# Gated cross-attention and FP4 feed-forward: a new order of the start, rounding sums in PSUM, and layer norm on ScalarE

**Profiler page.** How to read it: one execution, slowest core, us unless ns; L and a number is a source line. 1 busy time by engine, 2 the same in 40 slices (tenths; PEclk the granted TensorE clock), 3 DMA queues, 4 the chain that set the end, 5 groups by cost and what they waited for, 6 DMA issues and landing times.

```text
span 928.0 us, 11506 instructions
## 1 busy us (share of the span) xinstructions
PE 877.2 (95%) x4253; PEld 451.1 (49%) x4253; DVE 712.5 (77%) x1094; ACT 327.6 (35%) x595; POOL 333.2 (36%) x278
## 2 busy tenths in 40 slices
PE   7889947987999999999999999999999999999997
PEld 3555513643455445544554455445544464444442
DVE  6996899759787779677968797778777877777742
ACT  3356413562234233432343233422442234233220
POOL 4374353423433233233333333333333333333320
PEclk9999978998999999999999999999999999999999
DMA  9613011023322333242223222322222222242222
GB/s 323 219 62 109 1 32 40 12 48 82 101 55 54 95 60 54 43 100 55 55 54 99 54 54 55 100 54 54 55 54 51 49 55 44 55 70 57 55 44 65
DMA packets 141361, 64.45 MB, mean 69 GB/s; under 512 B 126447, under 2 KB 126455, under 8 KB 141305
## 3 DMA queue, kind: packets, MB, share of 16 engines
q1 hardware_dynamic: 141305, 63.73, 29.1%
HBM read 22.76 MB, written 8.39 MB: 34 GB/s over the span
## 4 chain that ended last, share of the span: by engine, by line
PE 81%; DVE 10%; issue 5%; ACT 2%; POOL 1%; DMA 1%; SPq 0%; DVEq 0%; POOLq 0%; ACTq 0%
PE bank L1302 52%; PE bank L1402 24%; PE bank L1378 3%; PE bank L1296 1%; DVE arena L928 1%; DVE arena L930 1%; DVE valo L878 1%; PE bank L1308 1%; DMA arena<-in_L_ffn_w_gate_dram 1%; POOL arena L454 1%; DVE xn L978 1%; DVE h_parts L881 1%; DVE stats L966 1%; ACT wgu_lo L613 0%; DVE xwork L930 0%
## 5 line engine op out<-in xcount | busy, mean ns | idle before, releaser
L1302 PE MATMUL bank<-wgu_hi,x_T 128*128 128x512 f16 (+1 forms) x1536 | 444.2, 363 | 5.7 <-DVE ring L1103 5.7
L1302 PE MATMUL bank<-wgu_lo,x_T 128*128 128x512 f16 (+1 forms) x768 | 279.2, 364 | 0.0
L1402 PE MATMUL bank<-wd,arena 128*128 128x512 f16 x1056 | 236.8, 381 | 5.9 <-DVE ring L1073 5.9
L1302 PEld LDWEIGHTS bank<-wgu_hi,x_T 128*128 128x128 f16 x1536 | 151.1, 98 | 163.8 <-issue 7.7
L1402 PEld LDWEIGHTS bank<-wd,arena 128*128 128x128 f16 x1056 | 103.5, 98 | 131.4 <-issue 9.1
L454 POOL TENSOR_TENSOR arena<-arena,h_s 128x1024 f32<-128x1024 f32 x64 | 88.9, 1390 | 142.2 <-issue 106.8
L454 POOL TENSOR_TENSOR arena<-arena,h_r 128x1024 f32<-128x1024 f32 (+1 forms) x60 | 92.7, 1545 | 129.9 <-DVE h_r L883 129.9
L683 ACT ACTIVATE arena<-bank,scal 128x512 f32<-128x512 f32 (+1 forms) x96 | 62.5, 651 | 213.8 <-PE bank L1302 213.8
L1302 PEld LDWEIGHTS bank<-wgu_lo,x_T 128*128 128x128 f16 x768 | 75.5, 98 | 80.6 <-issue 7.1
L454 POOL TENSOR_TENSOR xwork<-xwork,x_s 128x512 f32<-128x512 f32 x32 | 34.8, 1088 | 200.5 <-DVE xwork L930 200.5
L1049 DVE SCALAR_TENSOR_TENSOR arena<-arena,scal,bank 128x512 f32<-128x512 f32 (+1 forms) x90 | 62.1, 690 | 53.1 <-PE bank L1302 49.6
(11 more groups left out here) (136 smaller groups left out, 902.3 us busy)
## 6 DMA issues: line engine op xcount, KB each, us to landing
ring<-in_x_dram SPq DMA_DIRECT2D x8, 1024.0 KB, 5.0
out_dram<-ring SPq DMA_DIRECT2D x32, 256.0 KB, 2.0
arena<-in_L_ffn_w_down_dram SPq DMA_DIRECT2D x4, 704.0 KB, 4.4
arena<-in_L_ffn_w_gate_dram SPq DMA_DIRECT2D x5, 512.0 KB, 10.8
arena<-in_L_ffn_w_up_dram SPq DMA_DIRECT2D x5, 512.0 KB, 10.1
ring<-in_L_xattn_Wk_dram SPq DMA_DIRECT2D x4, 256.0 KB, 5.4
ring<-in_L_xattn_Wq_dram SPq DMA_DIRECT2D x4, 256.0 KB, 6.3
wd<-in_ctx_dram SPq DMA_DIRECT2D x1, 1024.0 KB
```

The source lines that it names most:

```text
L1302: ended = e.matmul(at, l, r, start=(i == 0), stop=(i == len(terms) - 1))
L1402: ended = e.matmul(down_ps[:, :], l, r, start=(k == 0 and i == 0), stop=(k == KH - 1 and i == 2))
```

**Old kernel.**

| | before |
|---|---|
| median of 3 runs | 933.63 us (928.69 to 934.36) |
| profiled execution | 929.75 us, span 928.0 us |
| TensorE busy | 877.2 us, 95% |
| VectorE busy | 712.5 us, 77% |
| ScalarE busy | 327.6 us, 35% |
| GpSimd busy | 333.2 us, 36% |
| mean granted TensorE clock | 0.982 |

**Computes.**

```python
def _layernorm(x, eps=1e-05):
    m = mean(x, axis=-1); v = var(x, axis=-1)
    return (x - m) / sqrt(v + eps)

def xattn(k, v, q, Wk, Wv, bv, Wq, bq, Wo, bo):     # k = v = ctx (8, 77, 512)
    kp = einsum('bsd,ed->bse', k, Wk)
    vp = einsum('bsd,ed->bse', v, Wv) + bv
    qp = einsum('bsd,ed->bse', q, Wq) + bq
    probs = softmax(einsum('bqd,bkd->bqk', qp, kp) / sqrt(512))
    return einsum('bqd,ed->bqe', einsum('bqk,bkd->bqd', probs, vp), Wo) + bo

def fp4_quant_dequant(x):                           # blocks of 16 along the last dimension
    scale = maximum(max(abs(xb)) / 6.0, 1e-12)
    idx = searchsorted(_MID, abs(xb / scale))
    return _GRID[idx] * sign(xb) * scale            # grid 0 .5 1 1.5 2 3 4 6

def ffn(x, w_gate, w_up, w_down):                   # (1408, 512) twice, (512, 1408)
    h = silu(fp4(x) @ fp4(w_gate).T) * (fp4(x) @ fp4(w_up).T)
    return fp4(h) @ fp4(w_down).T

x = x + tanh(g_xattn) * xattn(ctx, ctx, _layernorm(x), ...)   # x (8, 512, 512)
x = x + tanh(g_ffn) * ffn(_layernorm(x), ...)
```

**Patch.** The order of calls in all five programs is new up to tile 3: attention work stands between the transposes and the subtractions of each weight pair, and the first gate and up products stand inside the loop over the pairs. Weight transposes use two PSUM banks (2 and 3) in place of three (2, 3, 4); banks 6 and 7 hold the intermediate sum of the rounding of the gate and up weights, which was in SBUF. Layer norm is applied by ScalarE as scale and bias, with the bias (minus mean times rstd) made by GpSimd. The down products of tile 1 and of the tile before the last use bank 6. TensorE begins with 10 small matmuls. Excerpts of the diff:

```diff
+    WARM = 10
...
+        banks = ctx.enter_context(nc.psum_tensor("banks", [P, 8 * BANK], F32))
+        bank = [banks[:, i * BANK:(i + 1) * BANK] for i in range(8)]
+        sum_ps = banks[:, 6 * BANK:8 * BANK]
+        def down_at(t):
+            return 6 if t in (1, NT - 2) else 4
...
         def gu_bank(n):
-            return (2, 3, 4)[n % 3]
+            return (2, 3)[n % 2]
...
             def ln1(b):
                 w.wait_ge(ln1_mv, b + 1)
                 e.tensor_scalar(mv1[:, :, 1], mv1[:, :, 1], LN_EPS, None, ALU.add).then_inc(*step())
+                e.tensor_scalar(shift1[:, :], mv1[:, :, 0], -1.0, None, ALU.mult).then_inc(*step())
                 w.wait_ge(pool_step, step.n)
-                e.tensor_tensor(rstd1[:, :], mv1[:, :, 1], neg_half[:, :], ALU.pow).then_inc(ln1_rstd, 1)
+                e.tensor_tensor(rstd1[:, :], mv1[:, :, 1], neg_half[:, :], ALU.pow).then_inc(*step())
+                w.wait_ge(pool_step, step.n)
+                e.tensor_tensor(shift1[:, :], shift1[:, :], rstd1[:, :], ALU.mult).then_inc(ln1_rstd, 1)
...
+            def x_apply(t):
+                w.wait_ge(x_rstd, t + 1)
+                if t > 0:
+                    w.wait_ge(xq_made, t)
+                e.activation(x_v, x_tile(t), ACT.Identity, bias=shift2[:, :], scale=rstd2[:, :]).then_inc(x_norm, 1)
...
-            def round_negated(v, square):
-
-                e.scalar_tensor_tensor(v, square, FLOOR, v, ALU.add, ALU.add).then_inc(*step())
+            def round_negated(v, square, between=None):
+
+                between = v if between is None else between
+                e.scalar_tensor_tensor(between, square, FLOOR, v, ALU.add, ALU.add).then_inc(*step())
                 w.wait_ge(dve_step, step.n)
-                return e.scalar_tensor_tensor(v, square, FLOOR, v, ALU.add, ALU.subtract)
+                return e.scalar_tensor_tensor(v, square, FLOOR, between, ALU.add, ALU.subtract)
 
             def gu_round(j):
                 w.wait_ge(gu_c, j + 1)
-                round_negated(chunk(j)[0], wide_c(j)).then_inc(gu_neg, 1)
+                if j > 0:
+                    w.wait_ge(gu_neg, j)
+                round_negated(chunk(j)[0], wide_c(j), sum_ps).then_inc(gu_neg, 1)
...
             def x_scales(t):
                 if t > 0:
                     w.wait_ge(xq_made, t)
-                w.wait_ge(x_rstd, t + 1)
-                e.tensor_scalar(x_v, x_tile(t), mv2[:, 0:1], rstd2[:, 0:1], ALU.subtract, ALU.mult).then_inc(*step())
-                w.wait_ge(dve_step, step.n)
+                w.wait_ge(x_norm, t + 1)
                 block_tops(x_v, x_s[:, :])
```

VectorE's program from the scales of the eighth pair on:

```diff
-            ln1_apply(0)
+            gu_scales(7)
             gu_round(2)
+            gu_scales(8)
             gu_round(3)
-            gu_scales(7)
+            gu_scales(9)
+            gu_scales(10)
             gu_round(4)
-            gu_scales(8)
-            gu_round(5)
-            gu_scales(9)
-            gu_round(6)
-            gu_scales(10)
             scale_bo()
+            for j in range(5, NPAIR):
+                gu_round(j)
+            value_row()
             softmax(0)
-            gu_round(7)
+            down_tops(0)
+            value_rows(0)
             sums(0)
-            value_row()
-            gu_round(8)
-            value_rows(0)
-            gu_round(9)
-            for i in range(TILES):
-                values(0, i)
+            down_tops(1)
+            ln1_stats(1)
+            values(0, 0)
             x_stats(0)
```

More of the change, by code:

```diff
@@ L180, in build, with down_ps @@
         bo_rows = h_parts[:, :].bitcast(F32)[:, 2 * NDB:2 * NDB + D]
-        bank = [ctx.enter_context(nc.psum_tensor(f"bank{i}", [P, BANK], F32)) for i in range(8)]
-        down_ps, att_ps = bank[4], bank[5]
+        banks = ctx.enter_context(nc.psum_tensor("banks", [P, 8 * BANK], F32))
+        bank = [banks[:, i * BANK:(i + 1) * BANK] for i in range(8)]
+        sum_ps = banks[:, 6 * BANK:8 * BANK]
+        att_ps = bank[5]
+        def down_at(t):
+            return 6 if t in (1, NT - 2) else 4
+        def down_ps(t):
+            return bank[down_at(t)]
         pairs = []
@@ L233, in rows_of @@
             return min(P, ROWS - r * P)
-        turns = [("bias", 0)] + [("ctx", r) for r in range(CT)] + [("bqk", 0), ("gu_top", 0), ("gu_pow", 0)]
-        turns += [("wo", r) for r in range(KD)] + [("xn", i) for i in range(TILES)] + [("d_top", 0), ("d_pow", 0)]
+        first = [("bias", 0)] + [("ctx", r) for r in range(CT)] + [("bqk", 0), ("gu_top", 0), ("gu_pow", 0)]
+        first += [("wo", r) for r in range(KD)]
+        turns = [("d_top", 0), ("d_pow", 0)]
         for t in range(NT):
@@ L247, in build @@
         turn_bank = {name: (6, 7)[n % 2] for n, name in enumerate(turns)}
+        turn_bank |= {name: (2, 3)[n % 2] for n, name in enumerate(first)}
+        turn_bank |= {("xn", i): 4 for i in range(TILES)}
         def gu_bank(n):
-            return (2, 3, 4)[n % 3]
+            return (2, 3)[n % 2]
         def down_bank(r, g):
@@ L264, in value_bank @@
         def value_bank(b, i):
-            return (5, 6, 7, 5)[i] if b == 0 else 4 if b == 1 and i == 2 else 5
+            return (5, 4)[i % 2] if b == 0 else (5, 7, 4, 5)[i] if b == 1 else 5
         loads = {}
@@ L298, in build @@
             sem(n) for n in ("gu_top", "gu_pow", "p_ready", "d_top", "d_pow", "d_ready", "d_rec", "d_neg"))
[L299 to L300 removed]
+        ln1_mv, top_made, score_in, rden_made, x1_made = (
+            sem(n) for n in ("ln1_mv", "top_made", "score_in", "rden_made", "x1_made"))
         x_mv, x_rec, x_div, x_rounded, x_lo, h_made, x2_made = (
@@ L522, in pool_program @@
             gu_divide(5)
+            gu_divide(6)
             gu_times(0)
-            gu_divide(6)
             gu_times(1)
[L526 to L537, removed]
+            for j in range(2, 6):
+                gu_divide(j + 5)
+                gu_times(j)
+            for j in range(6, NPAIR):
+                gu_times(j)
+            ln1(1)
             x_stats(0)
-            gu_times(10)
             x_times(0)
@@ L641, in down_low, with ln1_apply @@
                            by_k(bank[down_bank(r, g)][:, 0:len(ks) * P], len(ks))).then_inc(d_lo, 1)
+            def ln1_apply(b):
+                w.wait_ge(ln1_rstd, b + 1)
+                if b > 0:
+                    w.wait_ge(xn_turned, TILES * b)
+                if b == 1:
+                    w.wait_ge(d_neg, 1)
+                for i in range(TILES):
+                    e.activation(xn1[:, i, :], x_tile(b * TILES + i), ACT.Identity, bias=shift1[:, i:i + 1], scale=rstd1[:, i:i + 1]).then_inc(xn_made, 1)
+            def x_apply(t):
[3 more added lines that the diff above has]
+                e.activation(x_v, x_tile(t), ACT.Identity, bias=shift2[:, :], scale=rstd2[:, :]).then_inc(x_norm, 1)
             def x_squares(t):
@@ L740, in scalar_program @@
                 e.copy(ctx_T[:, :, r * P:r * P + rows], by_k(bank[turn_bank["ctx", r]][:, 0:KD * rows], KD)).then_inc(ctx_sb, 1)
+            w.wait_ge(bqk_mm, 1)
+            e.copy(bqk_row[:, :], bank[mm_bank["bqk_row", 0]][0:1, 0:D]).then_inc(bqk_row_sb, 1)
+            gu_squares(3)
             w.wait_ge(bqk_turned, 1)
             e.copy(bqk_col[:, :], bank[turn_bank["bqk", 0]][:, 0:KD]).then_inc(bqk_sb, 1)
-            gu_squares(4)
             w.wait_ge(loads["ga"], 16)
@@ L768, in scalar_program @@
                 if j < 4:
                     xn_copy(0, j)
-                    vo_copy(j)
                 if j == 0:
-                    gu_squares(6)
+                    gu_squares(5)
+                if j == 1:
+                    vo_copy(1)
+                    gu_squares(7)
+                if j == 2:
+                    vo_copy(2)
+                    gu_squares(9)
+                if j == 3:
+                    vo_copy(3)
+                if j == 4:
+                    exps(0)
+                if j == 5:
+                    key_copy(6)
@@ L773, in scalar_program @@
                 if j == 6:
-                    key_copy(5)
+                    x_squares(0)
                 if j == 7:
-                    key_copy(6)
+                    key_copy(8)
+                    x_high(0)
+                    x_apply(1)
                 if j == 8:
-                    key_copy(7)
-                    key_copy(8)
+                    x_squares(1)
                 if j == 9:
-                    key_copy(9)
+                    down_folds()
+                    down_squares(0)
@@ L792, in scalar_program @@
-                if j == 3:
-                    gu_folds(9, 10)
-                    gu_squares(9)
-                if j == 4:
[L796 to L802, removed]
+                    gu_squares(10)
+                if j == 4:
+                    key_copy(5)
+                    prob_copy(0)
+                if j == 5:
+                    x_apply(0)
@@ L803, in scalar_program @@
+                if j == 6:
+                    key_copy(7)
```

(80 more changed lines are left out.)

154 lines of the change are left out of this document (67 added, 87 removed).

**Predicted.** It took TensorE to set the time late and VectorE to be the brake before 220 us; gains of about 11, 4, 5 and 1 us, less about 3, made 18 us off 933.6: 916 us, between 905 and 929.

**Outcome.** Faster: a run takes 4.8% less time than it did.

The changed kernel takes 886.57 us (median of 4 runs, 886.43 to 887.63), the kernel before 931.42 us beside it (4 runs, 928.69 to 934.36): a ratio of 0.952, with a 95% interval of 0.9483 to 0.9558, faster by 44.9 us. The profiled span fell from 928.0 to 885.8 us, TensorE's busy time from 877.2 to 866.8 us, VectorE's from 712.5 to 663.4 us, and the mean granted TensorE clock rose from 0.982 to 1.000.

A forecast was written before the change was run, and what follows sets the result against it.

The forecast's parts named there:

- the gain bounded by TensorE's idle time at its longest waits: Before 220 us: of 16.7 us idle from 110 to 150 us about 11 go; from 200 to 220 us about 5.
- A sum in PSUM brings 9 us of VectorE: 22 rounding operations costing 43.2 us: a PSUM sum saves half of each one's surplus over 1.1 us, 9 us together.
- Layer norm takes 12.2 us off VectorE: 8 layer-norm applications of 1177 ns and 3 of 1097 ns go from VectorE to ScalarE, together 12.2 us.
- late in the kernel it should cost nothing: From 300 us on TensorE is busy 619.56 of 628 us, so layer norm on ScalarE gains and costs nothing there.
- VectorE 21 us ahead at 144 us: By 144 us, work taken off VectorE puts it 21 us ahead, besides the new order.
- Two banks in place of three cost 3 us: Weight transposes with two PSUM banks instead of three: an allowance of about 3 us against the gain.
- The strongest way to the other side: Third bank lost: 11 pairs each expose 2.5 us waiting on ScalarE's low copies, 27 us, giving 943 us; slower by over 1%: 0.06.
- A second bank at the end saves about 1 us: At the kernel's end, a second bank for the tile before the last saves about 1 us.
- About 4 us of clock: From 110 to 150 us, about 4 us come back from TensorE's clock, granted at 0.66 to 0.81 from 120 to 150 us.

**Why the prediction was wrong.**

It forecast faster, at 916 us with 929 and 905 us as bounds; the kernel takes 886.57 us. The direction was right, and mostly the place: 38.6 of the 42.2 us of span are won ahead of the first down product, where VectorE is the brake. The sizes of most terms were not, and it took 18 us for what is 44.9.

**The main cause.** It is the new order of the programs with its banks, and next to it the rounding sum in PSUM, which frees one of VectorE's two rounding passes from a contention with GpSimd. Against the kernel before at 930.85 us, the new order with its banks alone, layer norm on VectorE and the rounding sum in SBUF, took 904.7 us: 26.2 us. The rounding sum in PSUM on top of it took 890.26 us: 14.4 us (15.9 us when it is taken out of the changed kernel alone, 902.42 us). Layer norm on ScalarE brought the last 3.7 us, to 886.57 us (2.3 us with the sum in SBUF). The forecast had no term of its own for the order, which is the largest of the three, and had the sum in PSUM for 9 us of VectorE's time.

**The main step that failed: the gain bounded by TensorE's idle time at its longest waits.** The forecast took 11 of the 16.7 us idle from 110 to 150 us, and 5 us, clock included, from the 7.6 us idle at 200 to 220 us. It read the gain off TensorE's longest waits and bounded it by them. All idle time ahead of the first down product fell from 41.6 to 13.05 us; in the first 110 us, which the sum left out, it fell from 13.8 to 8.3 us. These waits were also not the cause. With the evictions that the longest waits name moved ahead, in the kernel before, the waits on them fell from 15.3 to 1.1 us and the kernel took 933.7 us, 2.8 us more: other waits behind them came to 18.8 us, where there had been 2.2. With another bank for the attention product behind the 6.7 us wait it took 929.6 us, no gain outside the noise: the 3.9 us won there were lost behind the first down product. With rounding moved into VectorE's own two waits of 4.4 and 3.5 us, of which 1.2 us stayed, it took 929.8 us, no gain at all.

**What the order did in its place.** In the kernel before, two stretches follow each other: from 60 to 120 us TensorE is busy 57.2 us and VectorE 47.7 us, from 120 to 150 us TensorE 15.0 and VectorE 29.4 us. Each stretch has its own full engine, which would explain why moving one call only moves a wait. The order of all programs together mixes them: with it alone VectorE is busy 57.7 us from 60 to 120 us, and TensorE 27.9 us from 120 to 150 us. Of the profiled spans (22.5 us apart, where the medians are 26.2 apart) it won 6.8 us up to the last down subtraction, 9.4 us from there to the first down product, and 6.3 us behind it. Mixing is the reading that fits these figures; no run shows it by itself. Which moved calls carry the gain stays open; the three single changes just told don't.

**"A sum in PSUM brings 9 us of VectorE" was mis-sized.** VectorE's 22 passes fell by 9.1 us against the kernel before (43.2 to 34.1 us), as forecast, but within the new order, where the passes of several pairs follow each other directly, the same passes cost 48.9 us with the sum in SBUF and 34.1 us with it in PSUM, 14.8 us. The forecast saw only less SBUF traffic; what the runs show is that the two engines took turns, a pass of 2.99 us beside a GpSimd product of 1.93 us and 4.35 us for a weight pair, where with the sum in PSUM the second pass takes 1.22 us beside a busy GpSimd and a pair 2.87 us. The kernel's time moved by 14.4 to 15.9 us, so here the term reaches the end in full.

**"Layer norm takes 12.2 us off VectorE" did not reach the end, and that late in the kernel it should cost nothing failed.** The reading was too large as well: the forecast had VectorE 21 us ahead at 144 us, but 4.4 us of the 12.2 us (four applications at 143.8 us, one at 153.1 us) lay behind that point, so it was 17 us. On ScalarE layer norm brought 2.3 to 3.7 us: 4.4 to 6.6 us up to the last subtraction of the down weights, less 2.6 to 2.8 us behind the first down product (689.4 us with it and 686.6 us without). There TensorE's busy time is 1.7 us longer (683.45 to 681.78) and one wait of 0.5 us on ScalarE's normalized rows (L661) appears; where the rest of the 2.8 us goes wasn't isolated.

**"Two banks in place of three cost 3 us" is not borne out, and its price stays open.** TensorE's waits for ScalarE's low copies ahead of the transposes, the wait that a missing bank lengthens, are 3.6 us before the change, 4.1 us with the new order alone and 1.3 us in the changed kernel. No run gives the third bank back to the new order, so what it is worth there isn't known. The strongest way to the other side, 27 us of such waits, did not show at all.

**"A second bank at the end saves about 1 us" was right, but two terms beside it were left out.** With one bank for all down products the changed kernel takes 891.78 us, 5.2 us more. Of this 1.0 us lies at the last three down products (24.2 us in place of 23.2) and 4.4 us at the second one, tile 1, which waits 2.70 us for the bank and then needs 8.85 us for 33 matmuls in place of about 7.2. And in the kernel before the last three took 28.7 us, with a wait of 4.2 us and then 8.98 us for 33 matmuls in place of 7.3: 4.5 us of that went with the new order at the last tile, which no run tries alone. The forecast priced neither.

**"About 4 us of clock" was too small as well.** TensorE's busy time ahead of the first down product fell by 10.1 us. Its clock had been granted at 0.66 to 0.96 in seven of the ten-microsecond slices between 30 and 150 us, each beside idle time of TensorE, and at 0.83 from 200 to 220 us. The ten matmuls at the start are no rival: without them the kernel takes 888.14 us. Behind an idle stretch of 6.7 us, from 207.3 to 214.0 us, two 512-column float32 matmuls took 2.08 us where they had taken 1.12 us at 201.7 us, and the granted clock from 210 to 215 us is 0.64. Behind the wait that ended at 144 us, 128x512 float16 matmuls start 0.43 us apart where they start 0.22 us apart at 194 us, so these are the lower (1.2 GHz) and the higher (2.4 GHz) of the clock's two levels. The Trainium skill's "TensorE: Matmul & The Clock Gate", section "Part 1: The HAM clock gate (the "warmup" mystery)", tells of a state at half rate, 1.2 GHz, to which TensorE goes back when idle; the 0.43 us against 0.22 us agree.

**What to carry to other kernels.**

A wait of the bounding engine names the operation that came last, not what made it late. If the engine behind it is full, taking the wait away may only move it, as it did in the runs here: look for work that can leave the full engine, or for a neighbouring stretch in which the other engine is full, and mix the two. Before costing an elementwise pass of VectorE, put its duration beside GpSimd's rows in time order; where both read SBUF and take turns, moving one operand to PSUM can be worth more than the pass's own time shows, here 14.4 us of the kernel for 9.1 us seen against the kernel before. Idle time of TensorE was paid a second time in its clock, with 10.1 us of busy time beside 28.5 us of idle time. And a run that takes a part back has to be read by place: the time of the run with one bank fitted a cause at the end, but most of its 5.2 us lay at the second down product.

**What the runs showed of the hardware that was not expected.**

- A two-input VectorE pass over 128x1024 took 1.22 us with GpSimd idle and 2.42 to 2.99 us beside a GpSimd product, with both inputs in SBUF. With one input in PSUM it took 1.22 us throughout, GpSimd busy or not. A pass with both inputs in SBUF that only writes PSUM was still lengthened, to 1.51 to 2.96 us, and lengthened GpSimd's product from 1.93 to 2.91 us.
- ScalarE applies layer norm to 128x512 in 0.81 us on average where VectorE took 0.54 us behind 300 us. Though neither engine is the full one there, the move lengthened the part behind the first down product by 2.6 to 2.8 us; why is open.
